# A macaron block on one core: attention as small work items with banks by class, 16-bit slot lists, and the slot half as outer loop

**Profile.** How to read it: one execution, slowest core, us unless ns; L and a number is a source line. 1 busy time by engine, 2 the same in 40 slices (tenths; PEclk the granted TensorE clock), 3 DMA queues, 4 the chain that set the end, 5 groups by cost and what they waited for, 6 DMA issues and landing times. The chain is left out here.

```text
span 854.4 us, 15784 instructions
## 1 busy us (share of the span) xinstructions
PE 761.5 (89%) x6076; PEld 665.8 (78%) x6076; DVE 445.2 (52%) x848; ACT 370.2 (43%) x611; POOL 310.7 (36%) x363
## 2 busy tenths in 40 slices
PE   4789999999999797878788887866899999999997
PEld 3479999999999775555555554444699999999997
DVE  7755444634553047566666576256554446345530
ACT  4215544544553121555544556423155445445531
POOL 3164464455413370232311122201644644554133
PEclk9899999999999986989898999898999999999999
DMA  9434554254322252222022010052344542543222
GB/s 331 116 104 109 140 143 113 59 149 129 93 55 26 26 173 76 76 78 77 4 77 101 22 58 28 26 171 55 101 113 136 143 113 62 149 128 93 58 26 25
DMA packets 60070, 80.27 MB, mean 94 GB/s; under 512 B 11140, under 2 KB 46980, under 8 KB 59988
## 3 DMA queue, kind: packets, MB, share of 16 engines
q1 hardware_dynamic: 44660, 60.35, 21.1%
q0 software_dynamic: 15360, 19.23, 12.3%
HBM read 51.72 MB, written 19.01 MB: 83 GB/s over the span
## 5 line engine op out<-in xcount | busy, mean ns | idle before, releaser
L610 DVE SCALAR_TENSOR_TENSOR second_h_lo<-second_ps_h,second_h_hi 128x320 fp32r<-128x320 f32 x128 | 62.9, 492 | 104.5 <-ACT second_h_hi L469 104.5
L610 DVE SCALAR_TENSOR_TENSOR first_h_lo<-first_ps_h,first_h_hi 128x320 fp32r<-128x320 f32 x128 | 62.9, 492 | 104.5 <-ACT first_h_hi L469 104.5
L386 POOL DMA_INDIRECT after_first<-first_scaled,first_add_now x40 | 69.4, 1735 | 115.5 <-ACT first_scaled L462 112.9
L386 POOL DMA_INDIRECT out_dram<-second_scaled,second_add_now x40 | 69.2, 1729 | 115.3 <-ACT second_scaled L462 112.7
L1101 DVE TENSOR_REDUCE at_maxima<-at_ps_front 128x4 f32<-128x512 f32 (+2 forms) x96 | 96.3, 1038 | 16.8 <-PE at_ps_front L1229 16.4
L984 POOL TENSOR_SCALAR_AFFINE_SELECT at_probs<-at_probs 128x512 f32<-128x512 f32 x64 | 39.9, 635 | 173.9 <-ACT at_probs L1041 173.0
L1041 ACT ACTIVATE at_probs<-at_ps_keys 128x768 f32<-128x768 f32 (+1 forms) x96 | 81.8, 877 | 25.3 <-PE at_ps_keys L1260 23.6
L721 PE MATMUL first_ps_o<-first_w_hi,first_h_hi 128*128 128x256 f32 x320 | 91.2, 285 | 0.0
L721 PE MATMUL second_ps_o<-second_w_hi,second_h_hi 128*128 128x256 f32 x320 | 91.2, 285 | 0.0
L721 PE MATMUL first_ps_o<-first_w_lo,first_h_hi 128*128 128x256 f32 x320 | 90.0, 281 | 0.0
L721 PE MATMUL second_ps_o<-second_w_lo,second_h_hi 128*128 128x256 f32 x320 | 90.0, 281 | 0.0
(11 more groups left out here) (271 smaller groups left out, 1747.1 us busy)
## 6 DMA issues: line engine op xcount, KB each, us to landing
first_w_raw<-in_L_ffn_w_dram SPq DMA_DIRECT2D x16, 1024.0 KB, 8.7
second_w_raw<-in_L_ffn_w_dram SPq DMA_DIRECT2D x16, 1024.0 KB, 7.2
at_q_stack<-at_pre_hi SPq DMA_DIRECT2D x16, 256.0 KB, 2.4
at_k_stack<-at_pre_hi SPq DMA_DIRECT2D x16, 256.0 KB, 2.5
x<-_attn_hidden_states_dram SPq DMA_DIRECT2D x4, 512.0 KB, 5.5
normed_rows<-first_xn SPq DMA_DIRECT2D x4, 512.0 KB, 6.9
x<-after_first SPq DMA_DIRECT2D x4, 512.0 KB, 5.4
at_q_stack<-at_pre_lo SPq DMA_DIRECT2D x8, 256.0 KB, 2.6
```

The lines of the kernel that those rows point to most:

```text
L386: pool.indirect_dma_start(sum_rows, bass.IndirectOffsetOnAxis(ap=add_now[par][:, s:s + 1], axis=0), scaled[par][:, s, :], None, bounds_che ...
L610: v.scalar_tensor_tensor(h_lo[:, f, a * HALF:(a + 1) * HALF], ps_h[:, f % 2, a, 0:HALF], 0.0, h_hi[:, f, a * HALF:(a + 1) * HALF].bitcast( ...
```

**Timings so far.**

| | us |
|---|---|
| median of 3 runs | 856.07 |
| lowest, highest | 855.0, 860.45 |
| the profiled execution | 856.2 |
| its span, first to last instruction | 854.4 |

**Reference program.**

```python
x = x + 0.5 * ffn(layernorm(x), Wg, w1, w2)
x = x + attn(layernorm(x), w_qkv, w_o)       # 16 heads of 16 channels, causal
x = x + 0.5 * ffn(layernorm(x), Wg, w1, w2)

# ffn: 8 experts, top 2, room for 640 tokens each
probs = softmax(x @ Wg); gate, expert = top_k(probs, 2)
# tokens of an expert in order of arrival, at most 640; the rest are dropped
h = relu(dispatched @ w1[e])                 # 640 x 256 by 256 x 1024
out = h @ w2[e]                              # 640 x 1024 by 1024 x 256
y[token] += gate * out

# attn
scores = q @ k.T / 4; probs = softmax(causal(scores)); y = (probs @ v) @ w_o.T
```

**Modification.** In `attention`:
- Items are smaller: `rows`, `stacks`, `values` and `project` fill one bank each and come in two halves; `turns` becomes `maxima(u)` and `heads(b, k)`; `outputs` becomes `products(u, kt)`, four items, and `outputs(u)` (the turn).
- Banks by class: scores have two pairs of their own, keys one pair (each keys item waits until ACT has read the one before), all other items share two single banks. Products and maxima always take bank 0, outputs and heads bank 1, the rest alternate.
- The order comes from positions: keys(u, n) stands 10 steps of scores behind scores(u, n) (12 before), products up to 2.9 steps behind the last keys, outputs 1.8 steps behind the last product. SP follows the same list.

In `feed_forward`:
- The lists are laid out with the 8 pairs of a part innermost; all operands are 16-bit floats; a part of `of_lane` is one DVE instruction of 1,024 elements (4 for 32), and PE reads its operands with a step of 8 elements. The constant tables `lane` and `slot_tile` grow to 1,024 and 320 elements.
- Experts 0 and 1 are gathered straight from `gather_index`, without the copy.
- Both lo parts of the weights of expert 0 are made by DVE ahead of the logits; in the second phase DVE makes the hi parts too.
- w1 and w2 have separate load semaphores.
- The first product has the slot half outermost; its first half waits for the first two gathered batches only, and the second product waits by half.

```diff
+            base = eb("base", [P, K * T])
+            column = eb("column", [P, K * T], F16)
+            in_tile = eb("in_tile", [P, K * T], F16)
+            of_tile = eb("of_tile", [P, PARTS, LC, PART], F16)
+            of_lane = eb("of_lane", [P, PARTS, P, PART], F16)
...
-            gather(0, 0)
-            gather(1, 1)
+            gather_rows(0, gather_index[:, 0:ST])
+            gather_rows(1, gather_index[:, ST:2 * ST])
...
             if first_phase:
                 split_w1(0, 0)
+                split_w2(0, 0)
+            else:
+                v.wait_ge(w1_loaded, 16)
+                v.tensor_copy(w1_hi[0][:], w1_raw[:]).then_inc(w_hi_done, 1)
+                split_w1(0, 0)
+                v.wait_ge(w2_loaded, 16)
+                v.tensor_copy(w2_hi[0][:], w2_raw[:]).then_inc(w_hi_done, 1)
+                split_w2(0, 0)
...
+            for h in range(PARTS):
+                part = slice(h * PART, (h + 1) * PART)
+                v.tensor_tensor(of_tile[:, h], const.slot_tile[:], column[:, part].unsqueeze(1).broadcast_to([P, LC, PART]),
+                                ALU.is_equal).then_inc(tiles_ready, 1)
+                v.tensor_tensor(of_lane[:, h], const.lane[:], in_tile[:, part].unsqueeze(1).broadcast_to([P, P, PART]),
+                                ALU.is_equal).then_inc(lane_ready, 1)
...
+                h, i = n // PART, n % PART
+                if i == 0:
+                    pe.wait_ge(lane_ready, h + 1)
+                    pe.wait_ge(tokens_ready, h + 1)
+                last = pe.matmul(ps_x[:, 1, 0:LC], of_lane[:, h, :, i], tokens_of[:, h, :, i], start=(n == 0),
+                                 stop=(n == K * T - 1))
...
-                pe.wait_ge(x_split, len(XB) * (e + 1) + 2)
-                for f in range(FT):
-                    pe.wait_ge(h_split, 2 * (FT * e + f + 1))
+                for a in range(2):
+                    pe.wait_ge(x_split, len(XB) * e + 2 + (2 if a == 0 else 3))
+                    cs = slice(a * HALF, (a + 1) * HALF)
+                    for f in range(FT):
+                        n = FT * a + f
+                        pe.wait_ge(h_split, 2 * FT * e + n + 1)
...
+    STEPS = 6
+    LAG = 10
+    HOME = {'products': 0, 'maxima': 0, 'outputs': 1, 'heads': 1}
+
+    def schedule():
+        yield -STEPS * UNITS, ("normalize", 0)
+        for u in range(UNITS):
+            begun, scored, ended = STEPS * u, STEPS * u + STEPS - 1, STEPS * u + STEPS - 1 + LAG
+            for n in range(STEPS):
+                yield begun + n, ("scores", u, n)
+                yield begun + n + LAG + 0.5, ("keys", u, n // 3, n % 3)
+            yield scored + 2.3, ("maxima", u)
+            for kt, late in enumerate((1.1, 2.2, 2.6, 2.9)):
+                yield ended + late, ("products", u, kt)
+            yield ended + 4.7, ("outputs", u)
+            if u % 2 == 1:
+                late = 1.4 if u // PER_BATCH < BATCH - 1 else 0.1
+                yield ended + 4.7 + late, ("heads", u // PER_BATCH, u % PER_BATCH // 2)
+            if u % PER_BATCH == PER_BATCH - 1:
+                for half, late in enumerate((6.9, 8.0)):
+                    last = u == UNITS - 1
+                    yield ended + 4.7 + (1.4 + late if not last else STEPS + half), ("project", u // PER_BATCH, half)
+        for b in range(BATCH):
+            begun = STEPS * PER_BATCH * b
+            for half in range(2):
+                yield begun - (21.8, 18.9)[half], ("rows", b, half)
+                yield begun + LAG + 2 * STEPS - 1 - (31.1, 28.4)[half], ("values", b, half)
+                for f in (2 * b, 2 * b + 1):
+                    yield 2 * STEPS * f - (15.8, 14.6)[half], ("stacks", f, half)
+            if b < BATCH - 1:
+                yield begun - 8.4, ("normalize", b + 1)
+
+    PLAN = [item for at, item in sorted(schedule(), key=lambda placed: placed[0])]
...
+        ps_scores = enter(nc.psum_tensor("at_ps_scores", [P, 2, 2, 512], F32))
+        ps_keys = enter(nc.psum_tensor("at_ps_keys", [P, 2, 512], F32))
+        ps_work = enter(nc.psum_tensor("at_ps_work", [P, 2, 512], F32))
...
+            def claim(item):
+                if item in BEFORE:
+                    wait_read(pe, BEFORE[item])
+                return work_bank(item)
...
+                if KEYS_AT[item] > 0:
+                    pe.wait_ge(keys_read, KEYS_AT[item])
```

More of the change, by code:

```diff
@@ L31 @@
 ROW = D + E
+PARTS = 4
+PART = K * T // PARTS
 class Chain:
@@ new lines, in attention, with bank_users @@
+    PLAN = [item for at, item in sorted(schedule(), key=lambda placed: placed[0])]
+    BANK, turn = {}, 0
+    for item in PLAN:
+        if item[0] in HOME:
+            BANK[item] = HOME[item[0]]
+        elif item[0] not in ("normalize", "scores", "keys"):
+            BANK[item] = turn % 2
+            turn += 1
+    def bank_users(bank):
+        return [item for item in PLAN if BANK.get(item) == bank]
+    def by_scalar(item):
+        return item[0] in ("maxima", "values", "products")
+    SCORES = [item for item in PLAN if item[0] == "scores"]
@@ L821, in attention @@
+    BEFORE = {}
+    for users in USERS:
+        BEFORE.update(zip(users[1:], users))
+    HI = [item for item in PLAN if item[0] in ("rows", "stacks", "heads")]
+    HI_DONE = {item: n + 1 for n, item in enumerate(HI)}
     STACK_DMAS, MAX_DMAS = 6, 2
@@ L1105, in negate, with heads @@
[L1105 to L1109 removed]
+                low(("stacks", f, which), pre_lo[:, which, :], pre_hi[:, which, :])
+            def heads(b, k):
+                low(("heads", b, k), heads_t_lo[:, k, :], heads_t_hi[:, k, :])
@@ new lines, in stacks @@
+            def stacks(f, which):
+                item = ("stacks", f, which)
+                bank = claim(item)
+                for k in range(DK):
+                    if which == 0:
+                        wait_read(pe, ("rows", f // 2, k))
+                    hi, lo = (w[:, 8 * k + 2 * which + f % 2, :] for w in (w_hi, w_lo))
+                    last = three(bank, (hi, xt[:, 0, k, :]), (hi, xt[:, 1, k, :]), (lo, xt[:, 0, k, :]),
+                                 first=(k == 0), end=(k == DK - 1))
+                finish(last, item)
@@ L1203, in values_in, with values @@
+            def values(b, half):
+                item = ("values", b, half)
+                bank = claim(item)
+                for k in range(DK):
+                    wait_read(pe, ("rows", b, k))
+                for n in range(QT // 2):
+                    t = half * (QT // 2) + n
                     at = slice(t * P, (t + 1) * P)
-                    out = banks[:, t // 2, t % 2 * D:(t % 2 + 1) * D]
                     for k in range(DK):
                         hi, lo = (w[:, 8 * k + 4:8 * k + 6, :].rearrange("p a c -> p (a c)") for w in (w_hi, w_lo))
-                        last = three(out, (xt[:, 0, k, at], hi), (xt[:, 0, k, at], lo), (xt[:, 1, k, at], hi),
-                                     first=(k == 0), end=(k == DK - 1))
@@ new lines, in outputs, with project @@
+            def outputs(u):
+                item = ("outputs", u)
+                bank = claim(item)
+                wait_read(pe, ("products", u, QT - 1))
+                for qt in range(QT):
+                    last = pe.transpose(bank[:, qt * P:(qt + 1) * P], o_t[u % 2][:, qt * P:(qt + 1) * P], const.identity[:])
+                finish(last, item)
+            def project(b, half):
+                item = ("project", b, half)
+                bank = claim(item)
+                for k in range(DK):
+                    wait_read(pe, ("heads", b, k))
+                for n in range(QT // 2):
+                    t = half * (QT // 2) + n
@@ L1300, in _ @@
                 if what != "normalize":
-                    {"rows": rows, "stacks": stacks, "values_in": values_in, "scores": scores, "turns": turns,
-                     "keys": keys, "outputs": outputs, "project": project}[what](*of)
+                    {"rows": rows, "stacks": stacks, "values": values, "scores": scores, "maxima": maxima, "keys": keys,
+                     "products": products, "outputs": outputs, "heads": heads, "project": project}[what](*of)
 def macaron_kernel(nc, hidden, w_qkv, w_o, Wg, w1, w2, out):
```

551 lines of the change are left out of this document (225 added, 326 removed).

**Predicted.** Expert loops were taken as bound by matmul count, attention by the order of short items between PE, DVE and ACT. Attention -23.4 and -3.6, prologues -8.7: -35.7 from 856.2 gave 820 us, range 800 to 844.

**Effect.**

| | before | after |
|---|---|---|
| median, us | 855.64 (4 runs) | 811.78 (4 runs) |
| lowest, highest | 855.0, 860.45 | 810.77, 814.92 |
| the profiled execution | 856.2 | 811.7 |

What follows compares the result with a forecast made beforehand.

Steps and rivals of the forecast that it cites:

- the term from the first scores to the last maxima: Attention's main stretch: 187 us for 210.4, -23.4 us, from 15 us for ten items and 86 at 2.0 us.
- 10.4 PE work + 1.2 pauses + 0.4 clock: Attention, time per unit between `o_t` copies: PE work, PE standing still and lower clock, together 12.0 us for 13.63.
- Rival 1: Attention: the pieces mesh, PE's pauses all but go, clock stays up; 11.0 us a unit, 806 us; chance 0.22.
- The keys pair: Attention: the single keys pair brings a new wait of keys matmuls for `at_probs`, some 0.5 us a time.
- Rival 3: Attention: each of six keys items shows its whole wait at the single pair; 15.1 us a unit, 865 us; chance 0.07.
- Rival 2: Attention: PE waits for ACT before keys instead of DVE before scores; 13.6 us a unit, 843 us; chance 0.16.
- The end of attention: From the last maxima to attention's end: 31.5 us for 35.1, -3.6 us, with a low clock in the projection.
- Lists: Both prologues: DVE is done with a part of the lists in 1.0 to 1.6 us for 2.24; -0.8 us a phase.
- Gathers: Prologues: -0.9 us a phase without the copy; DVE splits moved away, -1.6 us in the first phase, -2.4 in the second.
- Third batch: Prologues: PE's 1.02 us wait for the third batch's split before the first product goes; -1.0 us a phase.
- Second-phase splits: Second prologue: DVE makes two hi and two lo parts ahead of the logits; +0.5 us.
- Loops: Both expert loops: PE is busy end to end with the same matmuls, so 0 us.

Runs made afterwards that it cites:

- experiment 3: The kernel after with all four products, rows, stacks, values and projections whole again, each directly behind one another; 844.64 us, ratio 0.9875 to the kernel before.
- experiment 7: The kernel after with the two-input lo splits of expert 0's weights behind the finished list again; 822.12 us, ratio 0.9599 to the kernel before.
- experiment 8: The kernel after without the 8 filler matmuls behind each of the first three parts of the lists; 815.65 us, ratio 0.9538 to the kernel before.
- experiment 2: The kernel after with the slot half innermost again in the first product; 816.68 us, ratio 0.9541 to the kernel before.
- experiment 9: The kernel after with the lists' token product on DVE from a 16-bit table, no fillers between parts, 36 behind instead of 60; 806.62 us, ratio 0.9408.

**Why the prediction was right.**

The time was 811.8 us, inside the forecast case (809 to 833) and near its lower edge. 8.7 us more were gained than said, 6.1 of them in the term from the first scores to the last maxima. Step by step:

**What bounds attention: right in kind, one term wrong.** The pauses for maxima were named as what the change takes away, and they went. The first ten items took 14.8 us for the 15 said (315.4 to 330.2). The other 86 took 1.93 us each for 2.0. But the unit was put together wrongly: "10.4 PE work + 1.2 pauses + 0.4 clock". Over the first 13 units of the kernel after PE shows:

```profile
345.50:499.30 153.80, 150.87 (x1472) 88.35 (x1472) 115.33 (x177) 95.56 (x131) 38.05 (x66) 1.00 0.18 64
```

That is 11.6 us of busy PE a unit at full clock and 0.2 us of pauses. PE's busy time per matmul is 102.5 ns here and was 102.6 ns in the earlier trace rows at a clock of 0.93. Busy time times granted clock was therefore no measure of the work: 10.4 was 1.2 us too low (0.4 of it because this stretch holds 54 matmuls more than its counterpart), the pauses 1.0 and the clock 0.4 too high, and the errors nearly cancelled: 11.8 us for 12.0. That the unit came out so near was in part luck. Rival 1 (11.0 us a unit, pauses all but gone) had the mechanism right, and its time was out of reach with 11.6 us of busy PE. By the record PE now stands almost never in this stretch. Whether its 11.6 us are all work, or hold hand-overs between items that the record counts as busy (its weight loads wait 19.1 us for `at_probs` beside running matmuls), no run shows.

**The keys pair: right.** A new wait of 0.5 us a time was said and measured. Rival 3 was excluded because on average 1.4 us of other work lie between two keys items; experiment 3 shows how much hangs on this: with the same work in whole items the wait doubles and 33 us are lost. Rival 2 (the pauses move to ACT, 843 us) is what that kernel is.

**The end of attention:** 5.0 us for 3.6. A low clock was foreseen for the projection alone; that it may fall among the keys already was not, and where it did (experiments 7 and 8) this end is 4.8 us longer.

**Lists: the size failed.** 0.5 and 0.4 us for 0.8. DVE was at the low end of its bounds (0.69 us for 1,024 elements), but POOL's product, which had no term, went from 0.74 to 1.18 us and stretched `of_tile` to 0.92, and PE's fillers set the pace of a part, 1.89 us at the lower level. "If weight loads of the lists take much more than 0.1 us" was named as a sign against the forecast, and they do: in the last part of the second phase, at full clock,

```profile
L687 PEld LDWEIGHTS second_ps_x<-second_tokens_of,second_of_lane 128*128 128x128 f16 x8 | 0.7, 145 | 0.0
```

for 96 ns in the kernel before; at the lower level 151 for 104. That is the Trainium skill's line of 16 bytes (SBUF — State Buffer, Specifications), if it is that line, in a mild form: half as long again for one load, and not double. It makes 32 x 0.05 = 1.6 us at most, and the list does not show it: the eight products of a part take 0.80 us together, for 1.24 before.

**Gathers:** the copy was worth 0.4 us and not 0.9, since POOL takes 1.07 us from the list to the first gather without it (1.44 with). The splits were worth nearly what was said, 1.4 and 2.2 us for 1.6 and 2.4, and experiment 7 shows that it was they. **Third batch:** gone, as said. **Second-phase splits:** 0 for +0.5; the copies run at 1.22 us and all is done 1.4 us ahead of the logits. **Tables:** POOL needs 2.2 us more for them, of which 0.2 reach the end, as said.

**Loops: 0 said, -1.3 us each.** Not by the halves (experiment 2); the pace of the second product of experts 0, 4 and 6 (2.72 us a tile for 2.83) changed with the rest of the feed-forward part, and why is open.

**What to carry to other kernels.**

A hand-written order is fitted as a whole: undoing any one of four parts here (pieces, banks, lag, place of one turn) gave back 21 to 38 us, where all of attention had gained 33. Where two kinds of items share a bank, count the steps between them as carefully as data dependences, because the reader of the first may stand in a queue behind work that waits for the second. Where a resource class runs dry (here scores), deal its banks out again, and size fillers for the lower clock level, at which they last nearly twice as long (eight took 1.89 us for 1.04). And don't take busy time times granted clock for the work of a PE stream: at a clock of 0.93 and at full clock a matmul of this stream was busy for the same 102.5 ns.

**What the runs showed of the hardware.**

- A two-input fp32 instruction of DVE (2.29 us) holds up the gathers that POOL issues beside it: 2.88 and 1.76 us for 1.10 and 0.96 (experiment 7).
- The same attention code had its clock at 1.00 in one execution and at 0.50 to 0.75 in another behind the last scores, where PE stands up to 1.0 us in front of a keys item. Executions of one kernel on one chip lay up to 6 us apart, the longer ones at a lower mean clock (experiment 9: 804.1 us at 0.983 to 810.0 at 0.972); where they lost it only the profiled one shows, so 4 us of difference between two kernels have to be read by stage.
- 24 matmuls of one shape (the last three tiles of an expert's second product) took 2.72, 2.83 or 2.88 us at full clock, by expert and the same in both loops of one program, with one exception (expert 0 of the second loop in experiment 7).
- An iota of 128x1024 took POOL 1.94 us, eight times that of 128x128 (0.24).
